# Sorting half of a routed feed-forward: the next group's transposes ahead of the gate, normalising ahead of copying and exponentials

## The chip, the core and the metric

The kernel runs on one core of a Trainium2 chip. The metric is the device time of one execution in microseconds (us). Engines go by the profile's names: PE (TensorE, matrix products; PEld are its weight loads), DVE (VectorE), ACT (ScalarE), POOL (GpSimd), SP (SyncE, which issues DMAs here). Each engine works through its own list of instructions; engines wait for one another through semaphores.

## What is computed

The model is a "macaron" block on 16 x 512 = 8192 tokens of 256 numbers: a routed feed-forward layer, an attention layer, and the same feed-forward layer again, each on the layer-normed x and added to x. The change is in the feed-forward layer, which runs twice:

```python
def ffn(x, Wg, bg, We, be):                      # x: layer-normed tokens
    probs = softmax(x @ Wg + bg)                 # 256 logits for each token
    idx = argmax(probs)
    p = probs[idx]                               # = 1 / sum(exp(logits - max))
    e = idx % 8                                  # one of 8 experts
    return relu(x @ We[e] + be[e]) * p
x = x + 0.5 * ffn(layernorm(x), ...)
x = x + attention(layernorm(x), ...)
x = x + 0.5 * ffn(layernorm(x), ...)
```

## The kernel before

`ffn_phase` is called twice, before and after the attention. Each call has two halves. The **sorting half** finds each token's expert and writes its row (x, mean, 1/deviation, p/2 and the token's number) into a DRAM array `routed`, ordered by expert. The **tile half** then reads `routed` in tiles of 128 rows of one expert each, multiplies them by that expert's matrix and writes the sums back to the tokens' places. The change is in the sorting half alone.

The sorting half takes the 8192 tokens as 16 groups of 4 x 128 tokens. `gate_steps` runs `step(i, k, first, last)` for the 16 groups; the group's number is n = 4i + k, and `at(i, k + 1)` is the next group. Each engine has a `step` of its own, written out by hand; the order of the calls in it is the order of that engine's work. For group n they are:

- DVE: `statistics(n+2)` (mean and variance), `tops(n)` (largest logit and its index, for the two halves of the gate in turn, each after `gate_ready`), `mark(n)` (one-hot of the expert), `route(n-1)` (the row number of each token), `offset(n+2)` (L449: -mean/deviation into `shift`, then `ln_shift`).
- POOL: `deviation(n+2)` (L285, L287: 1/deviation), `scatter(n-1)` (L294: 4 indirect DMAs into `routed`, after `rows_ready` from `route`).
- ACT: `transposed(n+1)` (L352: copies the transposed tokens from two PSUM banks into `xT`), `copy_x(n)` (L359: x into `rows`), `exps(n)` (L370: 4 exponentials with their sums), `normalise(n+2)` (L342: 4 instructions that make `xn`, after `ln_shift` of that group).
- PE: `gate(n)` (two halves, each one L633 for the bias and 8 recorded L638 for the logits), `transposes(n+1)` (L623: 8 transposes, after `xn_ready` of that group), `ranks(n-1)` (L651 and L653: 14 small products that count tokens per expert).

`xn`, `xT`, the gate's PSUM banks, `top`, `onehot` and the ranks' banks have two buffers each; x and rows have four. The two waits of which the steps below speak are these:

```python
def transposes(i, k, first):     # PE
    pe.wait_ge(xn_ready, n + 1)
def normalise(i, k, first):      # ACT
    act.wait_ge(ln_shift, n + 1)
```

Here n is the number of the group that the call itself is for.

Of the kernel before, what the change touches and what calls it, by code (L numbers as in the profile page):

```python
# [26 lines left out]
GR = 4  # L27
# [24 lines left out]
def ffn_phase(nc, name, psum, const, x_in, x_out, routed, w, weights=None, load_next=None):  # L52
# [15 lines left out]
    with ctx:  # L68
# [118 lines left out]
        def at(i, k):  # L187

            return i + k // GR, k % GR

        def tile_at(i, k):
            return i + k // RING, k % RING

        def gate_steps(eng, step):

            turns = groups // GR
            for k in range(GR):
                step(0, k, True, False)
            for i in range(1, turns - 1):
                for k in range(GR):  # L200
                    step(i, k, False, False)
            for k in range(GR):
                step(turns - 1, k, False, True)

        def tile_steps(eng, step):

            turns = N // RING
            for k in range(RING):
                step(0, k, True, False)
            for i in range(1, turns - 1):  # L210
                for k in range(RING):
                    step(i, k, False, False)
            for k in range(RING):
                step(turns - 1, k, False, True)

        def pad(eng, start):

            eng.wait_ge(plan_ready, 1)
            for e in range(start, E, 2):
                row = eng.value_load(start_i[0:1, e:e + 1], min_val=0, max_val=spare - P)  # L220
                eng.dma_start(routed[bass.ds(row, P), :], padding[:]).then_inc(padded, 16)

        with nc.Block() as block:
# [107 lines left out]
            @block.scalar  # L331
            def _(act):
                act.preload_act_table(ACT.Exp)

                def normalise(i, k, first):
                    n = GR * i + k
                    act.wait_ge(x_loaded[k], 16 * (i + 1))
                    act.wait_ge(ln_shift, n + 1)
                    if not (first and k < 2):
                        act.wait_ge(xT_ps_ready, DC * (n - 1))  # L340
                    for t in range(GT):
                        last = nc.scalar.activation(xn[:, k % 2, t, :], x[:, k, t, :], ACT.Identity,  # L342
                                                    bias=shift[:, k, t:t + 1], scale=mv[:, k, t, 1:2])
                    last.then_inc(xn_ready, 1)

                def transposed(i, k, first):
                    n = GR * i + k
                    for c in range(DC):
                        act.wait_ge(xT_ps_ready, DC * n + c + 1)
                        if c == 0 and not (first and k < 2):  # L350
                            act.wait_ge(gate_ready, 2 * (n - 1))
                        nc.scalar.activation(xT[:, k % 2, c, :], xT_ps[c][:], ACT.Copy).then_inc(xT_ready, 1)  # L352

                def copy_x(i, k, first):
                    n = GR * i + k
                    act.wait_ge(x_loaded[k], 16 * (i + 1))
                    if not first:
                        act.wait_ge(scattered[k], 16 * GT * i)
                    nc.scalar.activation(rows[:, k, :, 0:D], x[:, k], ACT.Copy).then_inc(x_copied, 1)  # L359

                def exps(i, k, first):
                    n = GR * i + k
                    for h in range(2):
                        act.wait_ge(top_ready, 2 * n + h + 1)
                        for t in range(2 * h, 2 * h + 2):
                            if not (first and k == 0):
                                act.wait_ge(exp_done, GT * (n - 1) + t + 1)
                            if not (first and k < 2) and t == 0:
                                act.wait_ge(route_step, ROUTE_STEPS * (n - 2) + 1)
                            nc.scalar.activation(junk[:, t, :], gate_ps[2 * (k % 2) + h][:, (t % 2) * D:(t % 2 + 1) * D], ACT.Exp,  # L370
                                                 bias=ntop[:, k % 2, t:t + 1],
                                                 accum_out=esum[:, k % 2, t:t + 1]).then_inc(exp_done, 1)

                def step(i, k, first, last):
                    if not (last and k == GR - 1):
                        to = at(i, k + 1)
                        transposed(*to, first and k < GR - 1)
                    copy_x(i, k, first)
                    exps(i, k, first)
                    if not (last and k >= GR - 2):  # L380
                        normalise(*at(i, k + 2), first and k < GR - 2)

                for k in range(2):
                    normalise(0, k, True)
                transposed(0, 0, True)
                gate_steps(act, step)
                pad(act, 1)

                def expert_out(i, k, first):
                    j = RING * i + k  # L390

                    act.wait_ge(pre_ready, j + 1)
                    nc.scalar.activation(act_out[:, k % SHORT, :], pre[:, k % SHORT, :], ACT.Relu,  # L393
                                         scale=srow[:, k, D + 2:D + 3]).then_inc(act_ready, 1)

                def tile_transposed(i, k, first):
                    j = RING * i + k

                    act.wait_ge(sxT_ps_ready, j + 1)
                    nc.scalar.activation(sxT[:, k % SHORT], sxT_ps[k % SHORT][:, 0:DC * P].rearrange("p (c t) -> p c t", c=DC),  # L400
                                         ACT.Copy).then_inc(sxT_ready, 1)

                def tile_step(i, k, first, last):
                    if not (last and k >= RING - 2):
                        tile_transposed(*tile_at(i, k + 2), first and k < RING - 2)
                    if not (first and k == 0):
                        expert_out(*tile_at(i - 1, k + RING - 1), first)

                for k in range(2):
                    tile_transposed(0, k, True)  # L410
                tile_steps(act, tile_step)
                expert_out(N // RING - 1, RING - 1, False)
# [200 lines left out]
            def _(pe):  # L613
                ident = const["ident"]

                def transposes(i, k, first):
                    n = GR * i + k
                    pe.wait_ge(xn_ready, n + 1)
                    for c in range(DC):
                        if not (first and k == 0):  # L620
                            pe.wait_ge(xT_ready, DC * (n - 1) + c + 1)
                        for t in range(GT):
                            last = nc.tensor.transpose(xT_ps[c][:, t * P:(t + 1) * P], xn[:, k % 2, t, c * P:(c + 1) * P], ident[:])  # L623
                        last.then_inc(xT_ps_ready, 1)

                def gate(i, k, first):
                    n = GR * i + k
                    pe.wait_ge(xT_ready, DC * (n + 1))
                    for h in range(2):
                        logits = gate_ps[2 * (k % 2) + h]  # L630
                        if not (first and k < 2):
                            pe.wait_ge(exp_done, GT * (n - 2) + 2 * h + 2)
                        nc.tensor.matmul(logits[:], ones[0:3, :], bg_rows[:].unsqueeze(1).broadcast_to([3, 2, D]),  # L633
                                         start=True, stop=False, skip_group_check=True)
                        for t in range(2 * h, 2 * h + 2):
                            out = logits[:, (t % 2) * D:(t % 2 + 1) * D]
                            for c in range(DC):
                                last = nc.tensor.matmul(out, xT[:, k % 2, c, t * P:(t + 1) * P], wg[:, c, :], start=False,  # L638
                                                        stop=c == DC - 1, skip_group_check=True)
                        last.then_inc(gate_ready, 1)  # L640
# [13 lines left out]
                    last.then_inc(rank_ready, 1)  # L654

                def step(i, k, first, last):
                    gate(i, k, first)
                    if not (last and k == GR - 1):
                        transposes(*at(i, k + 1), False)
                    if not (first and k == 0):  # L660
                        ranks(*at(i - 1, k + GR - 1), first)

# [892 lines left out]
```

## Time and profile before

| | us |
|---|---|
| three runs, median (lowest, highest) | 1425.34 (1424.83, 1432.03) |
| profiled execution | 1427.96 |
| its span | 1426.2 |
| 128 L638 pairs of the first sorting half, first to last start | 15.9 to 124.3 |
| the same of the second | 1183.9 to 1292.1 |
| busy in the whole span: PE, DVE, ACT, POOL | 1254.6, 1089.8, 792.4, 713.9 |

The busy shares are of the whole span, which is mostly attention; the sorting halves fill about 110 us each. What limits them is read from the timeline and the chain of waits in those stretches. "Idle before" in a row is the time the engine stood still just before the row, and the name behind it is what ended that.

### The profile page before, as it was taken

The numbers are of one execution on the slowest core, as the hardware profiler recorded it, in microseconds if no ns is written. First come the engines' busy times: TensorE is split into PE (matmuls) and PEld (weight loads), VectorE is DVE, ScalarE is ACT, GpSimd is POOL, SyncE is SP. The second block draws the span as 40 slices with busy tenths as digits, with TensorE's granted clock in tenths as the row PEclk, the third lists the DMA queues.
The fourth block names the chain that finished last, engine by engine and source line by source line (L and its number), as shares of the span: only waits on it lengthen the run. The fifth ranks groups of instructions, "written<-read, shape, count | busy, mean of one in ns | idle before, by whom it ended". The sixth has DMA issues, their size and how long they took to land. (4 is left out here: it accounts for less than half of the span.)

```text
span 1426.2 us, 28924 instructions
## 1 busy us (share of the span) xinstructions
PE 1254.6 (88%) x8166; PEld 753.6 (53%) x8166; DVE 1089.8 (76%) x4443; ACT 792.4 (56%) x1734; POOL 713.9 (50%) x1155
## 2 busy tenths in 40 slices
PE   5984898479999999999999999999999957884995
PEld 4663675225555555555555555555554525663773
DVE  6996788257888887878878878878876727995885
ACT  5884565115555555555555555555554526883663
POOL 2776477233544543553553544444453314774775
PEclk9998899579999999999999999999999988997998
DMA  5453564075555555556555555555555222443663
GB/s 192 153 172 129 161 192 154 30 168 162 138 134 155 160 136 159 157 135 166 150 137 164 145 144 162 142 149 156 143 145 149 61 72 91 150 139 121 189 193 97
DMA packets 151007, 205.14 MB, mean 144 GB/s; under 512 B 19946, under 2 KB 125954, under 8 KB 150722
## 3 DMA queue, kind: packets, MB, share of 16 engines
q1 hardware_dynamic: 121282, 118.04, 27.2%
q0 software_dynamic: 28416, 84.19, 23.2%
q8 instruction: 68, 1.11, 0.3%
q10 hardware_dynamic: 1152, 1.07, 0.2%
q14 instruction: 89, 0.73, 0.2%
HBM read 82.84 MB, written 72.13 MB: 109 GB/s over the span
## 5 line engine op out<-in xcount | busy, mean ns | idle before, releaser
L1294 ACT ACTIVATE at_probs<-bank 128x512 f32<-128x512 f32 (+1 forms) x768 | 389.8, 526 | 354.5 <-PE bank L1411 353.8
L1126 DVE CUSTOM_DVE_ANT_0 at_masked<-bank,at_causal 128x128 bf16<-128x128 f32 (+3 forms) x1024 | 460.9, 482 | 104.3 <-PE bank L1395 100.4
L1014 POOL TENSOR_SCALAR_AFFINE_SELECT at_probs<-at_probs 128x256 f32<-128x256 f32 x512 | 202.6, 420 | 440.9 <-ACT at_probs L1294 439.5
L1409 PE MATMUL bank<-at_qs,at_ks_hi 97*128 97x512 f16 (+3 forms) x1024 | 310.3, 303 | 6.6 <-ACT at_probs L1294 2.5
L1411 PE MATMUL bank<-at_qs,at_ks_lo 96*128 96x512 f16 (+3 forms) x1024 | 282.2, 301 | 0.0
L1395 PE MATMUL bank<-at_ks_hi,at_qs 96*128 96x128 f16 (+3 forms) x1024 | 267.1, 303 | 5.1 <-DVE at_nmax L1126 4.5
L687 PE MATMUL bank<-ffn_we,f_sxT 128*128 x576 | 160.6, 403 | 8.5 <-issue 6.9
L1409 PEld LDWEIGHTS bank<-at_qs,at_ks_hi 97*128 97x128 f16 x1024 | 99.3, 97 | 115.8 <-issue 49.4
L294 POOL DMA_INDIRECT routed<-f_rows,f_row_i x128 | 126.6, 989 | 61.2 <-issue 37.6
L1425 PE MATMUL bank<-at_probs,at_v 128*32 128x512 f32 (+3 forms) x2048 | 152.7, 439 | 2.5 <-POOL at_probs L1014 1.4
L1411 PEld LDWEIGHTS bank<-at_qs,at_ks_lo 96*128 96x128 f16 x1024 | 101.0, 99 | 94.4 <-issue 48.5
L1395 PEld LDWEIGHTS bank<-at_ks_hi,at_qs 96*128 96x128 f16 x1024 | 100.1, 98 | 82.0 <-DVE at_nmax L1126 15.9
L638 PE MATMUL bank<-ffn_wg,f_xT 128*128 128x256 f32 x512 | 132.8, 404 | 0.0
L687 PEld LDWEIGHTS bank<-ffn_we,f_sxT 128*128 128x128 f32 x576 | 100.1, 194 | 35.3 <-issue 25.4
L1425 PEld LDWEIGHTS bank<-at_probs,at_v 128*32 128x32 f32 x2048 | 63.1, 110 | 95.1 <-issue 84.4
L638 PEld LDWEIGHTS bank<-ffn_wg,f_xT 128*128 128x128 f32 x512 | 95.1, 196 | 26.3 <-issue 15.2
L393 ACT ACTIVATE f_act_out<-f_pre,f_srow 128x256 f32<-128x256 f32 x144 | 73.2, 508 | 51.2 <-DVE f_pre L586 48.2
L1136 DVE STREAM_TRANSPOSE at_o_T<-bank 128x512 f32<-128x512 f32 x64 | 45.3, 708 | 70.6 <-PE bank L1425 68.6
L322 POOL DMA_INDIRECT x<-f_y,f_to_i x72 | 72.6, 1009 | 40.2 <-DVE f_y L596 22.2
L322 POOL DMA_INDIRECT out<-f_y,f_to_i x72 | 72.8, 1011 | 38.3 <-DVE f_y L596 23.4
L678 PE MATMUL bank<-ident,f_sxn 128*128 128x128 f32 x288 | 58.1, 285 | 38.1 <-DVE f_sxn L578 37.8
L578 DVE TENSOR_SCALAR f_sxn<-f_srow 128x256 f32<-128x256 f32 x144 | 71.9, 500 | 23.3 <-DMA f_srow<-routed 23.3
(140 smaller groups left out, 2024.7 us busy)
## 6 DMA issues: line engine op xcount, KB each, us to landing
f_srow<-routed SPq DMA_DIRECT2D x144, 130.0 KB, 2.2
at_qs<-at_rot_q POOLq DMA_DIRECT2D x64, 256.0 KB, 3.3
at_ks_hi<-at_rot_k_hi POOLq DMA_DIRECT2D x64, 256.0 KB, 4.5
at_ks_lo<-at_rot_k_lo POOLq DMA_DIRECT2D x64, 256.0 KB, 4.8
f_x<-in_x SPq DMA_DIRECT2D x16, 512.0 KB, 4.0
at_x<-x SPq DMA_DIRECT2D x16, 512.0 KB, 4.8
scratch_k_hi<-at_k_hi SPq DMA_DIRECT2D x32, 256.0 KB, 2.6
scratch_k_lo<-at_k_lo SPq DMA_DIRECT2D x32, 256.0 KB, 3.0
```

What stands on the lines that cost most here:

```text
L294: nc.gpsimd.indirect_dma_start(out=routed, out_offset=bass.IndirectOffsetOnAxis(ap=row_i[:, k, t:t + 1], axis=0), in_=rows[:, k, t, :], in ...
L322: nc.gpsimd.indirect_dma_start(out=x_out, out_offset=bass.IndirectOffsetOnAxis(ap=to_i[:, k % SHORT:k % SHORT + 1], axis=0), in_=y[:, k % ...
L393: nc.scalar.activation(act_out[:, k % SHORT, :], pre[:, k % SHORT, :], ACT.Relu, scale=srow[:, k, D + 2:D + 3]).then_inc(act_ready, 1)
L638: last = nc.tensor.matmul(out, xT[:, k % 2, c, t * P:(t + 1) * P], wg[:, c, :], start=False, stop=c == DC - 1, skip_group_check=True)
L687: last = nc.tensor.matmul(product_ps[k % SHORT][:, 0:D], sxT[:, k % SHORT, c, :], we[:, c, bass.ds(column, D)], start=c == 0, stop=c == DC ...
L1014: nc.gpsimd.affine_select(out=tiles, in_=tiles, compare_op=ALU.is_ge, fill=0.0, base=0, pattern=[[0, 2], [1, P]], channel_multiplier=-1).t ...
L1126: last = nc.vector.tensor_tensor_reduce(masked[:, (p - (p > 2)) % 2, at:at + n], bank[:, at:at + n], causal[:, T - n:T], 1.0, MASKED, ALU. ...
L1294: nc.scalar.activation(probs[:, g % 2, hq, at:at + n], SC[(s + j) % 2][:, 0:n], ACT.Exp, scale=SCALE).then_inc(probs_ready, 1)
L1395: last = nc.tensor.matmul(out[:, at:at + n], qs[0:KC, slot, i * P:(i + 1) * P], ks_hi[0:KC, slot, 0:n], start=True, stop=True)
L1409: nc.tensor.matmul(bank[:, at:at + n], ks_hi[:, slot, keys], qs[:, slot, kt * P:T], start=True, stop=False)
L1411: last = nc.tensor.matmul(bank[:, at:at + n], ks_lo[:, slot, keys], qs[0:KC, slot, kt * P:T], start=False, stop=True)
L1425: last = nc.tensor.matmul(O[32 * hq:32 * hq + 32, kt * P:T], v[:, b % 2, kt, GH * g + hq, :], probs[:, g % 2, hq, K_OFF[kt]:K_OFF[kt] + K_ ...
```

## The change

On PE, `transposes` of group n+1 moves ahead of `gate` of group n. On ACT, `normalise` of group n+2 moves ahead of `copy_x` and `exps` of group n. No instruction is added or removed, and no wait changes its count. DVE, POOL and SP are as before.

```diff
@@ ScalarE, step(i, k, first, last)
                     if not (last and k == GR - 1):
                         to = at(i, k + 1)
                         transposed(*to, first and k < GR - 1)
+                    if not (last and k >= GR - 2):
+                        normalise(*at(i, k + 2), first and k < GR - 2)
                     copy_x(i, k, first)
                     exps(i, k, first)
-                    if not (last and k >= GR - 2):
-                        normalise(*at(i, k + 2), first and k < GR - 2)
@@ TensorE, step(i, k, first, last)
-                    gate(i, k, first)
                     if not (last and k == GR - 1):
                         transposes(*at(i, k + 1), False)
+                    gate(i, k, first)
                     if not (first and k == 0):
                         ranks(*at(i - 1, k + GR - 1), first)
```

On PE one step in the middle of the sorting half reads as follows, as a piece of the difference between the two orders (`f_xn` are the normalised tokens, `ffn_wg` the gate's weights, `f_onehot` the one-hot rows):

```order
-L633 MATMUL bank<-ffn_bg_rows,f_ones 128x512
-L638 MATMUL bank<-ffn_wg,f_xT 128x256 x4
-L633 MATMUL bank<-ffn_bg_rows,f_ones 128x512
-L638 MATMUL bank<-ffn_wg,f_xT 128x256 x4
 L623 MATMUL bank<-ident,f_xn 128x128 x8
+L633 MATMUL bank<-ffn_bg_rows,f_ones 128x512
+L638 MATMUL bank<-ffn_wg,f_xT 128x256 x4
+L633 MATMUL bank<-ffn_bg_rows,f_ones 128x512
+L638 MATMUL bank<-ffn_wg,f_xT 128x256 x4
 L653 MATMUL bank<-f_onehot,f_before 128x8
```

The transposes of the next group now stand ahead of both halves of this group's gate, and the ranks behind the gate.

On ACT the first steps read so before (`f_xn` is written by `normalise`, `f_xT` by `transposed`, `f_rows` by `copy_x`, `f_junk,f_esum` by `exps`):

```order
2 L342 ACTIVATE f_xn<-f_x,f_shift,f_mv 128x256 x8
3 L352 ACTIVATE f_xT<-bank 128x512 x4
4 L359 ACTIVATE f_rows<-f_x 128x4x256
5 L370 ACTIVATE f_junk,f_esum<-bank,f_ntop 128x256 x4
6 L342 ACTIVATE f_xn<-f_x,f_shift,f_mv 128x256 x4
```

And so after:

```order
2 L342 ACTIVATE f_xn<-f_x,f_shift,f_mv 128x256 x8
3 L352 ACTIVATE f_xT<-bank 128x512 x4
4 L342 ACTIVATE f_xn<-f_x,f_shift,f_mv 128x256 x4
5 L359 ACTIVATE f_rows<-f_x 128x4x256
6 L370 ACTIVATE f_junk,f_esum<-bank,f_ntop 128x256 x4
```

The four normalising instructions for group n+2 have moved up over the copy of x and the exponentials of group n.

## Rows read from the trace of the kernel before

**Rows 1.** The page's first line.

```profile
span 1426.2 us, 28924 instructions
```

**Rows 2.** Timeline of POOL, second sorting half: start us, us, engine, line, operation [idle before].

```profile
1247.78 1.04 POOL L287 TENSOR_TENSOR f_mv<-f_veps,f_power 128x4 f32<-128x4 f32 x1
1249.49 1.10 POOL L294 DMA_INDIRECT routed<-f_rows,f_row_i  x1 [0.67 <-issue]
...
1254.74 1.04 POOL L287 TENSOR_TENSOR f_mv<-f_veps,f_power 128x4 f32<-128x4 f32 x1
...
1305.60 0.96 POOL L294 DMA_INDIRECT routed<-f_rows,f_row_i  x1 [0.30 <-issue]
```

**Rows 3.** Timeline of all engines, one step of the second sorting half.

```profile
1247.65 0.19 DVE L485 TENSOR_TENSOR f_onehot<-f_ids,f_expert 128x32 bf16<-128x32 f32 x1
...
1248.85 0.17 DVE L449 SCALAR_TENSOR_TENSOR f_shift<-f_mv 128x4 f32<-128x4 f32 x1 [0.16 <-POOL f_mv L287]
...
1249.10 2.07 ACT L342 ACTIVATE f_xn<-f_x,f_shift,f_mv 128x256 f32<-128x256 f32 x4 [0.30 <-issue]
...
1251.23 1.09 PE L623 MATMUL bank<-ident,f_xn 128*128 128x128 f32 x8 [0.60 <-ACT f_xn L342]
...
1251.92 1.08 ACT L352 ACTIVATE f_xT<-bank 128x512 f32<-128x512 f32 x2 [0.75 <-PE bank L623]
...
1252.16 0.17 PE L653 MATMUL bank<-f_onehot,f_before 128*128 128x8 bf16 x1
...
1253.06 0.39 PE L633 MATMUL bank<-ffn_bg_rows,f_ones 3*128 3x512 bf16 x1 [0.41 <-ACT f_xT L352]
...
1255.62 1.99 PE L638 MATMUL bank<-ffn_wg,f_xT 128*128 128x256 f32 x8
```

**Rows 4.** Timeline of DVE: last half of `tops` to the end of `offset`, in one step.

```profile
1196.13 0.76 DVE L463 MAX8 f_top<-bank 128x8 f32<-128x256 f32 x2 [0.31 <-PE bank L638]
...
1199.36 0.15 DVE L449 SCALAR_TENSOR_TENSOR f_shift<-f_mv 128x4 f32<-128x4 f32 x1
```

**Rows 5.** Timeline of all engines, start of the second sorting half.

```profile
1180.38 1.97 PE L623 MATMUL bank<-ident,f_xn 128*128 128x128 f32 x8 [13.83 <-ACT f_xn L342]
...
1183.40 0.58 PE L633 MATMUL bank<-ffn_bg_rows,f_ones 3*128 3x512 bf16 x1 [1.05 <-ACT f_xT L352]
1183.91 3.78 PE L638 MATMUL bank<-ffn_wg,f_xT 128*128 128x256 f32 x8
...
1187.94 1.99 PE L638 MATMUL bank<-ffn_wg,f_xT 128*128 128x256 f32 x8
...
1189.97 0.76 DVE L463 MAX8 f_top<-bank 128x8 f32<-128x256 f32 x2 [0.47 <-PE bank L638]
...
1192.29 0.16 DVE L449 SCALAR_TENSOR_TENSOR f_shift<-f_mv 128x4 f32<-128x4 f32 x1
```

**Rows 6.** All L638 of each sorting half: durations in ns, first and last start.

```profile
L638 PE MATMUL bank<-ffn_wg,f_xT x256: 379/379/795, 15.9 to 124.3; 128*128 128x256 f32 x128
```

```profile
L638 PE MATMUL bank<-ffn_wg,f_xT x256: 379/379/794, 1183.9 to 1292.1; 128*128 128x256 f32 x128
```

**Rows 7.** Timeline of PE in the attention: first work after an idle stretch.

```profile
282.95 2.00 PE L1365 MATMUL bank<-at_ckvT,at_w_ku 128*128 128x512 f32 x2 [2.76 <-DVE at_q L1107]
```

```profile
303.43 1.05 PE L1365 MATMUL bank<-at_ckvT,at_w_ku 128*128 128x512 f32 x2
306.74 1.90 PE L1365 MATMUL bank<-at_ckvT,at_w_ku 128*128 128x512 f32 x2 [2.25 <-DVE at_q L1107]
```

```profile
1098.89 0.59 PE L1409 MATMUL bank<-at_qs,at_ks_hi 97*128 97x512 f16 x1 [2.26 <-DMA at_qs<-scratch_nmax]
```

**Rows 8.** Stretches: us, busy and count by engine, granted clock, DMA share, GB/s.

```profile
283.00:286.00 3.00, 3.00 (x4) 1.39 (x5) 0.87 (x2) 0.60 (x1) 2.36 (x3) 0.51 0.00 0
286.00:287.00 1.00, 1.00 (x3) 0.30 (x2) 0.32 (x1) 0.00 (x0) 0.74 (x2) 0.76 0.99 205
...
1098.00:1105.00 7.00, 6.11 (x29) 2.45 (x33) 2.19 (x9) 1.58 (x3) 2.24 (x5) 0.56 0.72 188
1105.00:1109.00 4.00, 4.00 (x38) 1.86 (x31) 2.50 (x10) 1.63 (x4) 0.52 (x2) 0.92 0.37 99
```

## The prediction, made blind

> **What bounds the kernel now.** I read the page's head first for the span [rows 1], then the timelines of the two sorting halves, because the diff touches nothing else. The two halves are alike: the logits' products run from 15.9 to 124.3 us in the first and from 1183.9 to 1292.1 in the second [rows 6], so one half is worked out and counted twice.
>
> In the middle of a half POOL is the limit. The reader should see that L287 starts at 1247.78 and again at 1254.74, a period of 6.96 us, and that between them POOL has four scatters with 0.30 or 0.67 us of its own issuing before each, and waits for nobody [rows 2]. PE and ACT have slack inside that period: PE stood 0.60 us for `xn`, ACT 0.75 us for the transposes [rows 3]. What keeps these two from holding up POOL is the lead that the order gives them: `transposes(n+2)` stands behind `gate(n+1)`, so `xn` of group n+2 has the whole of that gate, two halves, in which to be made.
>
> **The change part by part.** ACT first. `normalise(n+2)` goes ahead of `copy_x(n)` and `exps(n)`. It can't start before `offset(n+2)` has ended, and that is the last thing in DVE's step n, behind `tops(n)`, `mark(n)` and `route(n-1)`. Queued behind it on ACT are now the copy of x and the four exponentials of group n, whose sums `route(n)` needs one DVE step later, and the next `transposed`. This is worth nothing by itself: in the step shown, `xn` came out sooner than PE could need it by only 0.60 us, POOL hides that, and copy and exponentials fall into what will be a long wait for PE's next gate. I cost it at 0 (if the cover were gone, it would be the about 3 us of the copy and exponentials, once per group, and the cover below is longer than that).
>
> PE is where it is decided. `transposes(n+2)` now stands ahead of `gate(n+1)`. It waits for `xn` of group n+2; that waits for `offset(n+2)`; that stands behind `tops(n)` on DVE; and that waits for `gate(n)`. So `gate(n+1)`, which itself needs none of this, can't start until the whole of this chain has run after `gate(n)`. What was a lead of one step becomes a closed loop through PE, DVE, ACT and back to PE, once per group. The loop's terms, from the end of one gate to the end of the next:
>
> - DVE from the first row of the last half of `tops` to the end of `offset`: 1196.13 to 1199.51, 3.38 us with `route` between [rows 4]; in the first step of a half, which has no `route`, 1189.97 to 1192.45, 2.48 us [rows 5]. Handing over from PE to DVE: 0.04 us (1187.94 + 1.99 to 1189.97) [rows 5].
> - DVE to ACT: `offset` ends at 1249.02, `normalise` starts at 1249.10, 0.08 us, and takes 2.07 us. ACT to PE: 0.06 us (1251.17 to 1251.23) [rows 3].
> - The transposes until the next thing on PE can start: 1251.23 to 1252.16, 0.93 us [rows 3].
> - The gate: 1253.06 to 1257.61, 4.55 us [rows 3].
>
> Sum: 0.04 + 3.38 + 0.08 + 2.07 + 0.06 + 0.93 + 4.55 = 11.11 us, against 6.96 now, if PE keeps its full clock. POOL, which has 6.96 us of work in a group, is then off the path, and so is ACT: after `normalise` it has the copy, the exponentials and the next `transposed`, about 4 us, and they end before the next gate does.
>
> The clock is the term that is not in the step shown. In the loop PE has 5.5 us of work and then stands for 3.38 + 2.07 and the handovers, 5.6 us, less the ranks. Before, in the sorting half, PE never stood that long. Three shorter stops elsewhere show what follows: after 2.76 us of standing two products took 2.00 us; after 2.25 us another such pair took 1.90, where the pair ahead of that stop took 1.05; after 2.26 us an attention product took 0.59 [rows 7]. The granted clock confirms it: 0.51 in 283 to 286 and 0.56 in 1098 to 1105 [rows 8], that is 1.2 GHz instead of 2.4. So I take it that each loop starts at the lower level. It does not stay there while PE goes on: at 282.95 the level was up again within 286 to 287 (0.76 of that 1 us: some 3.5 us after PE began); after 1098.89 it was up within 1105 to 1109 (0.92 of these 4 us: some 6.75 us after) [rows 8]. At the start of the half, half a gate took 3.78 at the lower level, and the other half 1.99 at the full [rows 5]: the low stretch costs about half its length. Low for 3.5 us costs 1.75 a loop, low for 6.75 us 3.4. Between these I take the middle, 5.1 us, which costs 2.55, since nothing in the rows places the loop nearer to one end: the loop is 13.66 us, with ends 12.86 and 14.5.
>
> On this place the notes can be weighed. The Trainium skill, page "TensorE: Matmul & The Clock Gate", section "HAM oscillation — how this bites in real kernels", tells of a kernel whose bursts of matmuls alternate with waits, so that every burst begins at the reduced clock and the price is paid on each turn instead of once. By that rule the charge of 2.55 us falls on every loop, as I have put it; by a clock that stays up, the first rival below holds. The stops in this trace agree with the rule, with 2.00 against 1.05 us for a pair.
>
> Now the sum for one half. In the second half `gate(0)` ends at 1189.93 [rows 5] and the last L638 at 1292.1 + 0.4 = 1292.5 [rows 6]: 102.6 us for 15 gates. After the change: `gate(0)` has `transposes(1)` ahead of it, which costs between 0 and 1.97 us (the price of eight transposes at the lower clock [rows 5]); I take 0.7, because the gate then reaches further into the full clock. The 14 loops end with `gate(14)`, since the last transposes are group 15's: 13.66 - 0.90 = 12.76 for the first, without `route`, and 13 x 13.66 = 177.6. `gate(15)` follows with the ranks at once, 4.55 + 0.3. Together 0.7 + 12.76 + 177.6 + 4.85 = 195.9, that is 93.3 us more than now. Behind the last gate the two last scatters stay where they are: their route waits for the same `tops`, 14.05 us from last gate to 1306.56 [rows 2], and I cost the tail at 0; were POOL no longer behind, it would be some 0.5 us better. Two halves: 186.6 us. The profiled execution took 1427.96, so 1614.6; it is 2.6 above the median of the three runs, so **1612 us**.
>
> **The rivals.** First, the clock stays up: if a stop of 5.6 us doesn't lower it in this place, the loop is 11.11, 28 x 2.55 = 71 us less: 1541. For it speaks only that in the sorting half no stop of this length is seen; against it the three stops above, all shorter.
>
> Second, the clock doesn't come up within a loop at all. Then the 5.48 us of PE's work cost 3.78/1.99 = 1.9 times as much, 10.4, and the loop 16.0: 28 x 2.4 = 67 us more: 1679. For it: PE's work in a loop is little longer than the longer of the two low stretches. Against it: the shorter.
>
> Third, on the other side: not slower. PE may run a gate that is ready past transposes that still wait. Then the loop isn't closed, `gate(n+1)` runs under the chain, POOL's 6.96 us a group stays the limit, and the time is the median of now, 1425. It decides from where the gate gets past the wait at all: while it can't, the chain of 11.11 us is longer than POOL's 6.96. Against it: the one-hot rows were written by 1247.84, and the ranks that read them started at 1252.16, behind transposes for which PE stood until 1251.23 although the ranks were ready [rows 3]. The Trainium skill, same page, section "Step-by-step: what each phase is for", says that PE draws only weight loads ahead and that matmuls stay in program order; by it the time is 1612 and not 1425, and the ranks' row agrees. The same time would follow if I had misread the counts of the waits and `xn` came a group earlier; 1425 includes that.
>
> **How the numbers follow.** The forecast, 12.86 to 14.5 a loop, has 0.78. It spans 1612 - 28 x 0.8 = 1590 to 1612 + 28 x 0.84 = 1635; handovers that are 0.25 us longer or shorter each loop add 7 us at both ends. Clock up throughout: 0.09 (1541). Low throughout: 0.07 (1679). Not slower: 0.04 (1425). Other: 0.02. With 0.2 outside, the range is that of the forecast with its handovers, a little widened: 1583 to 1645. About 0.5%, 7 us, is what a measurement can tell from no change here. Faster by more than that 0.01, within it 0.03, slower 0.96.
>
> **What would show it.** In the profile after: gates that start some 13.7 us apart (11.1 and 16.0 for the first rivals, 7 for the third); PE standing about 5 us before L623, released by ACT's `f_xn`, and ACT standing before L342, released by DVE's `f_shift`; POOL standing before its scatters for DVE's `f_row_i`; a granted clock between 0.5 and 1 in the sorting halves; a chain of waits that goes round DVE, ACT and PE. The attention and the tile halves should not move. The prediction is wrong if PE's wait before L623 stays below 1 us, or if the wait ends on something else.

## The result and the profile after

The changed kernel takes 1613.92 us (median; 1611.39 to 1615.59), against 1425.37 before: a ratio of 1.1307, 95% interval 1.1277 to 1.1338. The forecast was 1612. Of all executions told of below, one (1466.26 us, ScalarE's half alone) ran over 1.5% above the fastest of its kernel, and the ratio of that kernel leaves it out.

The head of the page of the kernel after, with four of its costliest groups (line, engine, operation, count | busy, mean ns of one | idle time of the engine just before them, and what ended most of it):

```profile
span 1613.3 us, 28922 instructions
...
PE 1318.2 (82%) x8166; PEld 802.0 (50%) x8166; DVE 1085.2 (67%) x4443; ACT 788.7 (49%) x1734; POOL 715.3 (44%) x1155
...
L294 POOL DMA_INDIRECT routed<-f_rows,f_row_i x128 | 126.6, 989 | 248.3 <-DVE f_row_i L513 200.3
L623 PE MATMUL bank<-ident,f_xn 128*128 128x128 f32 x256 | 62.9, 427 | 175.5 <-ACT f_xn L342 174.4
L463 DVE MAX8 f_top<-bank 128x8 f32<-128x256 f32 x128 | 48.8, 423 | 206.6 <-PE bank L638 206.6
L342 ACT ACTIVATE f_xn<-f_x,f_shift,f_mv 128x256 f32<-128x256 f32 x128 | 66.1, 588 | 234.7 <-issue 206.0
```

The span grew by 187.1 us over [rows 1], and no engine got more than 2 us of work, apart from PE's 64 us, which are the same matmuls at a lower clock. What grew is standing, in three places that wait for one another in a ring: PE before the transposes, for `xn` (174 us); DVE before the maxima, for the gate (207); ACT before `normalise` (235, of which the profile puts 206 down to "issue"; the timeline below shows `offset` ending just before). Outside the ring POOL stands before its scatters, for the rows (200).

One loop of the second sorting half after, from the timeline of all engines (the step to compare is [rows 3]):

```profile
1397.92 1.97 PE L623 MATMUL bank<-ident,f_xn 128*128 128x128 f32 x8 [5.33 <-ACT f_xn L342]
...
1399.82 0.60 PE L633 MATMUL bank<-ffn_bg_rows,f_ones 3*128 3x512 bf16 x1
...
1400.36 3.31 PE L638 MATMUL bank<-ffn_wg,f_xT 128*128 128x256 f32 x8
...
1403.92 1.99 PE L638 MATMUL bank<-ffn_wg,f_xT 128*128 128x256 f32 x8
...
1405.95 0.76 DVE L463 MAX8 f_top<-bank 128x8 f32<-128x256 f32 x2 [0.47 <-PE bank L638]
...
1409.21 0.15 DVE L449 SCALAR_TENSOR_TENSOR f_shift<-f_mv 128x4 f32<-128x4 f32 x1
...
1409.44 2.07 ACT L342 ACTIVATE f_xn<-f_x,f_shift,f_mv 128x256 f32<-128x256 f32 x4 [7.86 <-issue]
...
1410.09 1.09 POOL L294 DMA_INDIRECT routed<-f_rows,f_row_i  x1 [7.35 <-DVE f_row_i L513]
...
1411.57 1.97 PE L623 MATMUL bank<-ident,f_xn 128*128 128x128 f32 x8 [5.33 <-ACT f_xn L342]
...
1413.47 0.60 PE L633 MATMUL bank<-ffn_bg_rows,f_ones 3*128 3x512 bf16 x1
...
1414.01 3.31 PE L638 MATMUL bank<-ffn_wg,f_xT 128*128 128x256 f32 x8
```

Follow it down: the gate ends at 1405.91, the maxima start 0.04 us later, `offset` ends at 1409.36 (3.41 us), `normalise` runs from 1409.44 to 1411.51 and the transposes start at 1411.57. From one L623 to the next it is 13.65 us. The bias product that opens the next gate comes 1.90 us behind the first transpose, not 0.93, and the first half of the gate takes 3.31 us against 1.99 for the second: the clock.

Stretches of the kernel after: first PE's work ahead of one rise of the clock and behind it, then two whole loops (us, busy and count by engine in the order PE, PEld, DVE, ACT, POOL, granted clock, DMA share, GB/s):

```profile
1397.50:1403.20 5.70, 5.28 (x16) 3.98 (x17) 0.00 (x0) 4.09 (x12) 4.21 (x6) 0.51 0.61 185
1403.20:1405.50 2.30, 2.30 (x11) 1.59 (x10) 1.73 (x7) 0.00 (x0) 0.00 (x0) 1.00 0.01 4
...
1387.50:1401.15 13.65, 8.32 (x42) 6.08 (x41) 6.63 (x36) 5.80 (x16) 5.27 (x7) 0.75 0.26 80
1401.15:1414.80 13.65, 8.32 (x41) 6.07 (x41) 6.63 (x36) 5.79 (x16) 5.27 (x7) 0.75 0.27 77
```

Each loop here runs 5.3 us of PE's work at 1.2 GHz, as from 1397.92 to about 1403.2, and the rest at 2.4. The loops come to this length only in time: in the first half they take 13.0, 14.2 and 14.0 us, and from the seventh on 13.65 to 13.68.

### The profile page after: what moved, and what is told of

It reads as the page before. It is cut to its first block and busy times, and to the rows that moved or that the text cites. A ratio compares the mean times of both kernels' runs of the same rounds, so it can differ in the third digit from the quotient of the medians.

```text
span 1613.3 us, 28922 instructions
## 1 busy us (share of the span) xinstructions
PE 1318.2 (82%) x8166; PEld 802.0 (50%) x8166; DVE 1085.2 (67%) x4443; ACT 788.7 (49%) x1734; POOL 715.3 (44%) x1155
## 5 line engine op out<-in xcount | busy, mean ns | idle before, releaser
L623 PE MATMUL bank<-ident,f_xn 128*128 128x128 f32 x256 | 62.9, 427 | 175.5 <-ACT f_xn L342 174.4
L463 DVE MAX8 f_top<-bank 128x8 f32<-128x256 f32 x128 | 48.8, 423 | 206.6 <-PE bank L638 206.6
L342 ACT ACTIVATE f_xn<-f_x,f_shift,f_mv 128x256 f32<-128x256 f32 x128 | 66.1, 588 | 234.7 <-issue 206.0
L638 PE MATMUL bank<-ffn_wg,f_xT 128*128 128x256 f32 x512 | 168.4, 486 | 0.0
L638 PEld LDWEIGHTS bank<-ffn_wg,f_xT 128*128 128x128 f32 x512 | 120.9, 248 | 42.0 <-issue 20.9
L623 PEld LDWEIGHTS bank<-ident,f_xn 128*128 128x128 f32 x256 | 50.2, 223 | 180.1 <-ACT f_xn L342 178.2
```

## The experiments

Eleven kernels were run. Each is a change to the kernel before or to the kernel after, and its ratio is to the kernel before on the same chip.

### Which half of the change closes the loop

TensorE's half alone, ScalarE in its old order:

```diff
 # TensorE, step
+                    if not (last and k == GR - 1):
+                        transposes(*at(i, k + 1), False)
                     gate(i, k, first)
-                    if not (last and k == GR - 1):
-                        transposes(*at(i, k + 1), False)
```

> Only the TensorE half: transposes(n+1) ahead of gate(n), ScalarE in the old order. Loop theory: the loop is closed all the same; ScalarE's copy and exponentials end some 2.7 us after the gate, before offset does at 3.4 us, so they are hidden; 13.65 us a loop and 1614 us as with both halves, within 10 us. Rival (the two halves of the change need each other, the loop closes only where ScalarE too runs ahead): well under 1550 us.

Measured: 1615.14 us, ratio 1.1298 (1.1265 to 1.1331), and loops of 13.65 us. TensorE's half is the whole loss. ScalarE's half adds nothing to it that these runs can tell.

ScalarE's half alone, TensorE in its old order:

```diff
 # ScalarE, step
+                    if not (last and k >= GR - 2):
+                        normalise(*at(i, k + 2), first and k < GR - 2)
                     copy_x(i, k, first)
                     exps(i, k, first)
-                    if not (last and k >= GR - 2):
-                        normalise(*at(i, k + 2), first and k < GR - 2)
```

> Only the ScalarE half of the change: normalise(n+2) ahead of copy_x(n) and exps(n), TensorE in the old order. Loop theory (the cost is the closed loop through TensorE's new order alone): the gate of n+1 doesn't stand behind the transposes of n+2, GpSimd's 6.96 us a group stays the limit, and the time is that of before, 1425 us, within 5 us. Rival (holding copy and exponentials behind offset costs by itself, since route(n) waits for the exponentials): up to the 3 us of copy and exponentials in each of 28 steps, so up to 1509 us.

Measured: 1451.72 us (1442.19 to 1466.26), ratio 1.0132 (1.0079 to 1.0185). Neither number: by the ratio ScalarE's half costs some 19 us alone, which is not nothing, and far from the 1509 us of the rival. The timeline of its profiled execution (1466.26 us, the longest of its four, so that the lengths in it are larger than those behind the ratio) shows a second loop:

```profile
1255.66 0.76 DVE L463 MAX8 f_top<-bank 128x8 f32<-128x256 f32 x2 [1.61 <-PE bank L638]
...
1259.16 2.07 ACT L342 ACTIVATE f_xn<-f_x,f_shift,f_mv 128x256 f32<-128x256 f32 x4 [1.98 <-issue]
...
1261.14 1.05 ACT L359 ACTIVATE f_rows<-f_x 128x1024 f32<-128x1024 f32 x1
...
1263.88 1.07 ACT L352 ACTIVATE f_xT<-bank 128x512 f32<-128x512 f32 x2
...
1265.00 0.60 PE L633 MATMUL bank<-ffn_bg_rows,f_ones 3*128 3x512 bf16 x1 [2.02 <-ACT f_xT L352]
...
1265.54 3.78 PE L638 MATMUL bank<-ffn_wg,f_xT 128*128 128x256 f32 x8
```

The copy and the exponentials now lie between `normalise` and the next `transposed`, and the gate stood 2.02 us for that `transposed`; the half gate behind it took 3.78 us, so the clock had fallen as well. The chain closes over two groups: from the end of the gate at 1255.62, 0.04 us ahead of the maxima, to the start of the gate two groups on at 1265.00 is 9.4 us, and with a gate of 4.55 it is 13.9, as much as two groups had before (2 x 6.97), and that without any low clock; in this execution two groups take 17.07. The four executions took 1442.19, 1447.32, 1456.12 and 1466.26 us at a mean granted clock of 0.947, 0.942, 0.934 and 0.925, so an execution that loses more has the lower clock. To see whether the work behind `normalise` is the cause, the copy alone was put back ahead of it:

```diff
 # ScalarE, step, from the kernel with ScalarE's half alone
-                    if not (last and k >= GR - 2):
-                        normalise(*at(i, k + 2), first and k < GR - 2)
                     copy_x(i, k, first)
+                    if not (last and k >= GR - 2):
+                        normalise(*at(i, k + 2), first and k < GR - 2)
                     exps(i, k, first)
```

> TensorE in the old order; on ScalarE normalise(n+2) goes ahead of exps(n) alone, copy_x(n) stays ahead of it. Theory on the ScalarE-only kernel's loss of 1.3% (a second loop, over two groups: gate(n), tops to offset(n+2) 3.4 us, normalise 2.1, copy and exponentials 2.7, transposed(n+2) 1.0, gate(n+2) 4.55, together 13.9 us for two groups, and a clock that falls because TensorE stands 2 us of them): taking the copy's 0.95 us out of it leaves 12.9 for two, 6.5 a group, under the 6.96 us of before; the loss goes, 1430 us within 7. Rival (any work held behind normalise costs, since ScalarE stands for offset): most of the 1.3% stays, 1442 us or more.

Measured: 1430.7 us, ratio 1.0020 (1.0004 to 1.0037). The loss is gone but for 0.2%, with `normalise` still ahead of the exponentials. So what stands between `normalise` and `transposed` makes the loss, and 1 us less of it, the copy, is enough to end it. What part of the loss is chain and what part clock was not measured.

### How much is the chain, how much the clock

Extra products on PE for the time in which it stands, 8 a step and then 11; nobody reads their results:

```diff
 # TensorE, step, from the kernel after
                     if not (first and k == 0):
                         ranks(*at(i - 1, k + GR - 1), first)
+                    if not (last and k >= GR - 2):
+                        for _ in range(8):
+                            nc.tensor.matmul(rank_ps[k % 2][:, D:2 * D], ident[:], wg[:, 0, :], start=True, stop=True,
+                                             skip_group_check=True)
```

> The changed kernel with 8 extra matrix products (128x256, about 0.5 us each at the full clock) behind the ranks of each step in which TensorE is going to stand; their results are used by nobody. They fill about 4 of the 5.3 us of standing. Theory of the prediction (the loop is 11.11 us of chain plus about 2.55 us for the low clock): the clock stays at 2.4 GHz, a loop takes 11.1 us, 28 x 2.55 = 71 us less: 1543 us, within 10. Rival (the low clock is a symptom, the 13.65 us are all chain): 1614 us or more.

Measured with 8: 1565.87 us, ratio 1.0948 (1.0914 to 1.0981), between the two expectations. In its trace, from one L623 to the next, 16 of the 28 loops take 11.0 to 11.6 us, most of them 11.2, and 12 take 12.8 to 12.9. The 8 products took 3.70 us, not 4, and left PE standing 1.77 us, and in the longer loops the clock had fallen. So the dose was too small.

> The changed kernel with 11 extra matrix products a step instead of 8 (8 took 3.7 us of the standing and left 1.77 in each loop, and the clock still fell in every other loop or so). 11 take 5.1 us and leave some 0.4. Theory (11.24 us, the loops of the kernel with 8 in which the clock stayed up, is the chain, and the rest is the clock): all loops 11.24 us, 28 x 2.4 = 68 us less than the changed kernel: 1547 us, within 5. Rival (extra work costs as much as the clock gives back): 1566 us or more.

Measured with 11: 1546.71 us, ratio 1.0843 (1.0816 to 1.0870). One loop, from the timelines of its engines, and two stretches of 60 us:

```profile
1358.67 0.77 DVE L463 MAX8 f_top<-bank 128x8 f32<-128x256 f32 x2 [0.47 <-PE bank L638]
...
1361.93 0.16 DVE L449 SCALAR_TENSOR_TENSOR f_shift<-f_mv 128x4 f32<-128x4 f32 x1
...
1362.17 2.07 ACT L342 ACTIVATE f_xn<-f_x,f_shift,f_mv 128x256 f32<-128x256 f32 x4 [5.44 <-issue]
...
1364.30 1.09 PE L623 MATMUL bank<-ident,f_xn 128*128 128x128 f32 x8 [0.48 <-ACT f_xn L342]
...
1365.32 0.38 PE L633 MATMUL bank<-ffn_bg_rows,f_ones 3*128 3x512 bf16 x1
...
1367.88 1.99 PE L638 MATMUL bank<-ffn_wg,f_xT 128*128 128x256 f32 x8
...
1370.06 5.00 PE L664 MATMUL bank<-ffn_wg,ident 128*128 128x256 f32 x22
1375.54 1.09 PE L623 MATMUL bank<-ident,f_xn 128*128 128x128 f32 x8 [0.48 <-ACT f_xn L342]
```

```profile
1250.00:1310.00 60.00, 57.31 (x330) 44.74 (x329) 34.25 (x187) 32.51 (x85) 25.19 (x29) 1.00 0.28 85
1310.00:1370.00 60.00, 57.59 (x338) 45.02 (x337) 35.00 (x188) 30.77 (x81) 28.82 (x34) 1.00 0.35 102
```

The clock is 1.00 in these 120 us, and from one L623 to the next it is 11.24 us. The terms of the chain give the same: 0.04 from the gate to the maxima, 3.42 to the end of `offset`, 0.08, 2.07 for `normalise`, 0.06, 1.02 from the transposes to the bias product and 4.55 for the gate. That splits the loss: of the 6.68 us by which a loop grew, 13.65 - 6.97, the chain is 11.24 - 6.97 = 4.27 us and the clock 2.41. Times 28 that is 120 and 67 us, together the 187 of the span.

### Is the clock a fixed charge

One more instruction in `normalise`, 0.49 us, in the ring:

```diff
 # ScalarE, normalise, from the kernel after
                         last = nc.scalar.activation(xn[:, k % 2, t, :], x[:, k, t, :], ACT.Identity,
                                                     bias=shift[:, k, t:t + 1], scale=mv[:, k, t, 1:2])
+                    for t in range(1):
+                        last = nc.scalar.activation(more[:, k % 2, t, :], x[:, k, t, :], ACT.Identity,
+                                                    bias=shift[:, k, t:t + 1], scale=mv[:, k, t, 1:2])
                     last.then_inc(xn_ready, 1)
```

The instruction writes `more`, a tile that nobody reads, whose declaration is left out here.

> The changed kernel with one more normalising instruction (0.49 us, into a tile that nobody reads) as the last in normalise, ahead of its signal: the chain of the loop grows from 11.11 to 11.6 us. Theory A (every term of the loop counts in full, the clock's 2.55 us is a fixed charge): 14.15 us a loop, 28 x 0.49 = 14 us more: 1628 us. Theory B (the clock rises and falls at times of its own and the loops have fallen into step with it; the loop after the change was 13.65 us in each of the last 20 steps, to 0.01): the low stretch of a loop gets shorter by as much as costs nothing, 13.65 us a loop still: 1614 us, within 4.

Measured: 1617.88 us, ratio 1.1319 (1.1285 to 1.1352), within the interval of the kernel after. Its timeline of PE (lines stand 4 lower), and the two loops as stretches:

```profile
1398.91 1.97 PE L627 MATMUL bank<-ident,f_xn 128*128 128x128 f32 x8 [5.82 <-ACT f_more L346]
...
1401.35 2.82 PE L642 MATMUL bank<-ffn_wg,f_xT 128*128 128x256 f32 x8
...
1412.56 1.97 PE L627 MATMUL bank<-ident,f_xn 128*128 128x128 f32 x8 [5.82 <-ACT f_more L346]
```

```profile
1387.50:1401.15 13.65, 7.83 (x41) 5.76 (x40) 6.63 (x36) 6.28 (x18) 5.28 (x7) 0.75 0.25 76
1401.15:1414.80 13.65, 7.83 (x41) 5.76 (x40) 6.63 (x36) 6.28 (x18) 5.28 (x7) 0.75 0.23 78
```

PE stood 0.49 us longer, 5.82 against 5.33, and the loop is still 13.65 us. The first half of the gate took 2.82 us instead of 3.31: PE came to its work 0.49 us later and the clock rose sooner after that: about 4.3 us of PE's work ran at the low level, from 1398.91 to about 1403.2, against 5.3. The granted clock over a loop is 0.75 in both kernels, and this one too starts with loops of up to 14.25 us and comes to 13.65. So the clock's term is not a fixed charge; around this chain length it takes up what is added to the chain. Why the clock rises when it does is not something these runs show.

The other direction, `offset` moved up on VectorE, first ahead of `route`, then ahead of `mark` as well:

```diff
 # VectorE, step, from the kernel after; first of the two
                     mark(i, k, first)
+                    if not (last and k >= GR - 2):
+                        offset(*at(i, k + 2), first and k < GR - 2)
                     if not (first and k == 0):
                         route(*at(i - 1, k + GR - 1), first)
-                    if not (last and k >= GR - 2):
-                        offset(*at(i, k + 2), first and k < GR - 2)
```

> The changed kernel with offset(n+2) ahead of route(n-1) on VectorE, behind mark(n): the chain of the loop shrinks by the route's about 0.85 us, from 11.11 to 10.26. Theory A (each term counts in full, the clock is a fixed charge): 12.8 us a loop, 28 x 0.85 = 24 us less: 1590 us. Theory B (loops in step with the clock): the low stretch gets longer instead, 13.65 us a loop: 1614 us, within 6.

Measured: 1599.88 us (1592.87 to 1602.15), ratio 1.1181 (1.1143 to 1.1219), between the two. The loops creep from 12.0 up to 13.5 us and fall back, again and again. From the maxima to the end of `offset` it is 2.58 us here; with the other terms of the 11.24 the chain is 10.40 us. With that chain the loops don't keep one length, and the gain is 14 us (18 by the ratios) where 24 were taken out of the chain.

> The changed kernel with offset(n+2) straight behind tops(n) on VectorE, ahead of mark and route: the chain shrinks by about 1.36 us, to 9.75. Theory A: 12.3 us a loop, 28 x 1.36 = 38 us less: 1576 us. Theory B: even a gate wholly at the low clock can no longer fill 13.65 us, the loops fall out of step and vary between some 11.5 and 13.2 us, on the mean 12.4: 1578 us. Both say that what stands between tops and offset is in the loop; if it is not, 1614.

Measured: 1568.38 us, ratio 1.0974 (1.0951 to 1.0996), 8 to 10 below both. The loops come to alternate between 11.75 and 12.13 us. From the maxima to the end of `offset` it is now 1.83 us instead of 3.41, 0.22 less than its expectation put in:

```profile
1391.33 0.76 DVE L463 MAX8 f_top<-bank 128x8 f32<-128x256 f32 x2 [0.58 <-PE bank L638]
...
1393.02 0.14 DVE L449 SCALAR_TENSOR_TENSOR f_shift<-f_mv 128x4 f32<-128x4 f32 x1
```

With 11.24 - 3.42 + 1.83 = 9.65 us of chain and 11.94 a loop, the clock costs 2.29 here, against 2.41 in the kernel after. What stands between `tops` and `offset` is in the ring; both theories hold that, and this run doesn't part them.

### Does the ring run through the whole gate

```diff
 # TensorE, step, from the kernel after; gate takes the halves that it is to do
+                    gate(i, k, first, (0,))
                     if not (last and k == GR - 1):
                         transposes(*at(i, k + 1), False)
-                    gate(i, k, first)
+                    gate(i, k, first, (1,))
```

> The changed kernel with transposes(n+1) between the two halves of gate(n) instead of ahead of both. Loop theory: the first half of the next gate now runs while TensorE would stand, and only the second half stays in the loop: 11.11 - 2.25 = 8.86 us at the full clock. TensorE still stands some 3 us a loop, so the clock falls and the transposes and the half gate that remain run low, up to 2.7 us more: between 8.9 and 11.6 us a loop, so 28 x 2.1 to 4.8 us less: 1480 to 1556 us, and still slower than before since 6.96 is less than any of these.

Measured: 1537.07 us, ratio 1.0747 (1.0722 to 1.0772). The timeline of PE (the gate's lines stand 1 lower):

```profile
1373.76 1.99 PE L639 MATMUL bank<-ffn_wg,f_xT 128*128 128x256 f32 x8
...
1378.85 1.82 PE L623 MATMUL bank<-ident,f_xn 128*128 128x128 f32 x8 [3.10 <-ACT f_xn L342]
...
1381.13 2.64 PE L639 MATMUL bank<-ffn_wg,f_xT 128*128 128x256 f32 x8
```

A half gate that needs nothing of the transposes now runs ahead of them, PE stands 3.1 us instead of 5.3, and most loops take 10.6 us. Half of the gate ahead of the wait gives back 77 of the 188 us (80 by the ratios).

### What bounded the kernel before

The addition of epsilon taken from GpSimd and given to VectorE:

```diff
 # VectorE, statistics, from the kernel before
                     last.then_inc(ln_aggr, 1)
+                    dve.wait_ge(ln_aggr, n + 1)
+                    if not (first and k < 2):
+                        dve.wait_ge(ln_rstd, n - 1)
+                    nc.vector.tensor_scalar(veps[:, k % 2, :], mv[:, k, :, 1], EPS, None, ALU.add).then_inc(ln_eps, 1)
 # GpSimd, deviation
-                    nc.gpsimd.tensor_scalar(veps[:], mv[:, k, :, 1], EPS, None, ALU.add).then_inc(ln_eps, 1)
```

Left out here: two waits that go with the line on GpSimd, and the second buffer that `veps` gets.

> The kernel before, with the addition of epsilon to the variance (L285) moved from GpSimd to VectorE; the order of ScalarE and TensorE is the old one. If GpSimd is what bounds the sorting halves before, its 6.96 us a group fall by about 0.36 us to 6.6, close to the 6.55 us at which TensorE and ScalarE went in the first steps: some 13 steps x 0.36 us in each half, 9 us less: 1416 us. Rival (VectorE, over nine tenths busy in these stretches, becomes the limit): 1425 us or more.

Measured: 1427.37 us, ratio 0.9984 (0.9969 to 0.9999), by the ratio a quarter of the expected gain. The period stayed at 6.98 us, as the timeline shows (L431 is `statistics`, L290 the scatter):

```profile
1248.19 1.41 DVE L431 BATCH_NORM_STATS2 f_stats<-f_x 128x6 f32<-128x256 f32 x4
...
1248.98 1.04 POOL L290 DMA_INDIRECT routed<-f_rows,f_row_i  x1 [1.06 <-DVE f_row_i L513]
...
1255.17 1.41 DVE L431 BATCH_NORM_STATS2 f_stats<-f_x 128x6 f32<-128x256 f32 x4
```

Where POOL had 0.67 us of its own issuing [rows 2], it now stands 1.06 us for DVE's rows: VectorE had become the limit at once. The same addition on VectorE, moved behind the first two maxima, where VectorE need not wait for its own aggregate:

> The kernel before, old order, with the addition of epsilon moved from GpSimd to VectorE, this time behind the first two maxima of tops, where VectorE need not wait for bn_aggr (moved straight behind bn_aggr it cost VectorE 0.4 us a group, and VectorE became the limit at 6.98). Theory (both GpSimd and VectorE bound the kernel before at almost the same period): GpSimd falls to 6.6 us, VectorE rises to about 6.85: 26 steps x 0.1 us, 3 us less, a ratio of 0.998. Rival (GpSimd alone bounded it): 9 us less, a ratio of 0.994.

Measured: 1428.78 us, ratio 0.9996 (0.9977 to 1.0014). From `offset` to `offset` it is 6.86 us in its timeline, 0.1 less than before, as expected, and POOL stands 0.96 us a group for VectorE's rows; over the whole kernel that gain is too little to be told from none. No version here beats the kernel before by more than 0.2%.

## Why the prediction was right, and where it was not

**The ring.** The prediction's sum for a loop was 11.11 us at the full clock. The kernel with 11 extra products, with its clock up throughout, has 11.24. Term by term there: `tops` to `offset` 3.42 (3.38 predicted), handovers 0.04, 0.08 and 0.06 (the same), `normalise` 2.07 (2.07), the gate 4.55 (4.55). The term that was short is the transposes: 1.02 us until the gate's bias product starts, not 0.93. The 0.93 was read where the ranks followed the transposes, and after the change it is the gate that follows them.

**The clock.** 2.55 us a loop were put in, 2.41 were measured, and the low stretch of 5.3 us lay near the middle value of 5.1. But the reason behind the number was wrong in one point. I added the charge to the chain as a term of its own, and took the middle for want of a better row. The kernel with 0.49 us more in the ring shows that the term gives way: the sum of chain and clock was held at 13.65 us. My 13.66 came out of a middle, not out of that; that it fell within 0.01 us is luck, since 0.13 too little chain and 0.14 too much clock cancel.

**The sum for a half.** In the first half the last L638 starts 201.8 us after the first (17.3 to 219.1), against 108.4 [rows 6]; in the second 200.0 (1278.6 to 1478.6), against 108.2:

```profile
L638 PE MATMUL bank<-ffn_wg,f_xT x256: 379/380/795, 17.3 to 219.1; 128*128 128x256 f32 x128
```

```profile
L638 PE MATMUL bank<-ffn_wg,f_xT x256: 379/379/795, 1278.6 to 1478.6; 128*128 128x256 f32 x128
```

So the last product starts 94.8 us later than before in the first half (219.1 against 124.3) and 186.5 us later in the second (1478.6 against 1292.1), where 93.3 and 186.6 were predicted: 1.5 us too little for one half and 1.6 too much for the other, which again cancel. The first `gate(0)` ends at 23.18 instead of 22.16, 1.0 us later where 0.7 was put in. The attention and the tile halves didn't move, as the prediction said: from the last product of the first half to the first of the second it is 1059.5 us (1059.6 before), and from the last of the second to the end of the span 134.7 (134.1).

**ScalarE's half at nothing.** In the changed kernel this holds: without it 1615.14, with it 1613.92. The cover that was named, the long wait for PE, is there. One reason given for it was misread: in the step shown `xn` did not come out 0.60 us sooner than PE could need it, PE stood 0.60 us for it [rows 3]. Without that cover it costs 1.3%, some 19 us, and not the "about 3 us once per group" that the prediction gave for that case: most of the 2.75 us of copy and exponentials has slack under the old period.

**GpSimd as the limit before.** POOL did wait for nobody [rows 2], and VectorE stood 0.16 us a step for POOL's L287 [rows 3], so the reading holds. What it left out is how near VectorE was: with the addition in its own list VectorE became the limit, at 6.98 and at 6.86 us. What less work on POOL alone would give was not run. The step didn't enter the sum beyond the old period, since the ring is longer than either.

**The rivals.** The clock that stays up (1541) didn't happen by itself; made to happen by extra work, it gives 1546.71. The clock that never rises fell with the 1.00 behind 1403.2; it had less for it than was said, as the prediction's own 10.4 us of PE's work at the low level is half as long again as 6.75, not a little longer. A gate that gets past waiting transposes fell with PE's 5.33 us of standing up to 1397.92, while the next gate had all it needed: its tokens had been copied by 1387.94 (ACT's L352) and its banks were free by 1386.98. Of the signs listed, two came out otherwise, for one reason: the profile ends ACT's 7.86 us before L342 with "issue" and not with DVE's `f_shift`, although `offset` ends 0.08 us before, and so the chain of waits has "issue" where DVE's part of the ring belongs. For a reader of the profile that wait has no name; the time at which `offset` ends gives it away.

## What to carry to other kernels

An instruction that waits can hold up what stands behind it in its engine's list, ready or not (here a ready gate behind the transposes, 5.33 us a loop); before moving one ahead of work that is ready, follow what it waits for, engine by engine, and see whether that chain passes through the very work it is moved ahead of. If it does, the move turns a lead of one step into a ring, and the ring's terms, read from one step of the trace, gave its period at the full clock to 0.13 us here. Price the clock with the standing, and don't take a low clock's cost as fixed: where standing and work alternate, it can absorb an added half microsecond or keep part of a saving.

## What was not expected

The loop's length did not follow the chain: 13.65 us with a chain of 11.24 and with one of 11.73, creeping between 12.0 and 13.5 with 10.40, and 11.75 and 12.13 in turn with 9.65. Extra products that nobody reads made the changed kernel 67 us faster, 1613.92 to 1546.71, by keeping the clock at 2.4 GHz, and too few of them (8, with 1.77 us of standing left) let it fall in 12 of 28 loops.
